# Making the joint matrix, the bias rows and the first four normalised tiles of the masked attention inside the graph stage

**Trace summary.** The page is one execution under the profiler, slowest core; times in us unless marked ns, Lnnn a source line. Parts: engine busy times, 40 slices in busy tenths (PEclk is TensorE's granted clock), DMA queues, the critical chain, the costliest instruction groups (busy, mean ns, idle before and its releaser), DMA issues. The chain is left out here.

```text
span 2814.1 us, 22878 instructions
## 1 busy us (share of the span) xinstructions
PE 2508.7 (89%) x7880; PEld 1102.7 (39%) x7880; DVE 2126.6 (76%) x2353; ACT 1523.3 (54%) x2453; POOL 383.9 (14%) x276
## 2 busy tenths in 40 slices
PE   5699989889997999989985789999999946999999
PEld 2244434444453434444442344444444422222224
DVE  3699999999956999999999566224334357999883
ACT  2899999999328999995997111111211212220212
POOL 0121112133201211332443100000000000000000
PEclk8799999999998999999997989999999978999999
DMA  3533211110002342222210241221431352011202
GB/s 112 189 112 108 69 33 37 41 39 29 25 19 82 86 131 80 62 68 68 66 34 15 63 135 60 72 78 60 135 105 62 118 203 90 1 46 46 83 9 82
DMA packets 145512, 207.88 MB, mean 74 GB/s; under 512 B 13960, under 2 KB 88584, under 8 KB 139880
## 3 DMA queue, kind: packets, MB, share of 16 engines
q1 hardware_dynamic: 145392, 206.38, 22.6%
HBM read 160.00 MB, written 46.33 MB: 73 GB/s over the span
## 5 line engine op out<-in xcount | busy, mean ns | idle before, releaser
L586 DVE SCALAR_TENSOR_TENSOR g_junk<-g_prob,g_next_trial 128x2048 uint8<-128x2048 f32 x462 | 1095.9, 2372 | 15.5
L693 ACT ACTIVATE g_junk_act<-g_prob,g_neg_trial 128x2048 uint8<-128x2048 f32 x175 | 350.2, 2001 | 3.2
L689 ACT ACTIVATE g_junk_act<-g_prob,g_neg_trial 128x2048 uint8<-128x2048 f32 x175 | 350.0, 2000 | 2.3
L1855 DVE SCALAR_TENSOR_TENSOR e_prob<-e_source,reach,edge 128x2048 f32<-128x2048 f32 (+1 forms) x160 | 298.5, 1921 | 42.1 <-PE e_acc L1886 14.4
L874 PE MATMUL g_psum<-g_B,g_late_room 128*128 128x512 f32 x512 | 245.0, 627 | 32.8 <-ACT g_late_room L631 23.4
L528 POOL TENSOR_SCALAR g_met_trial<-g_next_trial 128x4 f32<-128x4 f32 (+1 forms) x126 | 116.2, 922 | 1089.7 <-DVE g_next_trial L592 756.5
L1886 PE MATMUL e_acc<-e_prob,Wh 128*64 128x512 f32 x1024 | 231.1, 601 | 18.6 <-ACT Wh L1775 17.6
L874 PE MATMUL g_psum<-g_X,g_late_room 128*128 128x512 f32 x512 | 235.8, 608 | 9.7 <-ACT g_late_room L631 6.3
L1251 PE MATMUL t_psO<-V,t_PT 128*128 128x512 f32 x512 | 229.3, 596 | 4.7 <-ACT t_PT L1200 4.7
L529 POOL TENSOR_SCALAR g_next_trial<-g_next_trial 128x4 f32<-128x4 f32 (+1 forms) x126 | 228.4, 1813 | 9.0
L1236 PE MATMUL t_psL<-hT,qT 128*128 128x512 f32 x512 | 222.5, 592 | 3.9 <-DVE t_score L1155 2.4
(11 more groups left out here) (208 smaller groups left out, 3101.8 us busy)
## 6 DMA issues: line engine op xcount, KB each, us to landing
g_adj_T<-in_adj_t_dram SPq DMA_DIRECT2D x256, 128.0 KB, 2.3
g_late_room<-in_adj_dram SPq DMA_DIRECT2D x16, 1024.0 KB, 5.3
t_adj_rows<-in_adj_dram SPq DMA_DIRECT2D x16, 1024.0 KB, 8.2
t_adj_T<-in_adj_t_dram SPq DMA_DIRECT2D x16, 1024.0 KB, 6.1
y<-g_late_room SPq DMA_DIRECT2D x32, 256.0 KB, 3.1
g_row_in<-y SPq DMA_DIRECT2D x32, 256.0 KB, 2.8
e_source<-src SPq DMA_DIRECT2D x8, 1024.0 KB, 6.9
g_B<-in_x_dram SPq DMA_DIRECT2D x4, 1024.0 KB, 8.9
```

Of the source, the lines that this page charges most:

```text
L586: chain(nc.vector.scalar_tensor_tensor(out=junk[:, :], in0=row, scalar=at[:, m:m + 1], in1=row, op0=ALU.is_ge, op1=ALU.mult, accum_out=mas ...
L689: chain(nc.scalar.activation(junk_act[:, :], row, ACT.Sign, bias=neg_trial[:, :], accum_out=balance[:, :]))
L693: chain(nc.scalar.activation(junk_act[:, :], row, ACT.Relu, bias=neg_trial[:, :], accum_out=excess[:, :]))
L1855: nc.vector.scalar_tensor_tensor(out=tile_of(q, j, e), in0=source[:, p % 2, e, lo:hi], scalar=reach[:, j, h:h + 1], in1=edge[:, j, lo:hi], ...
```

**Starting point.**

| | us |
|---|---|
| median of 3 runs (2820.65 to 2825.95) | 2822.58 |
| the profiled execution | 2815.95 |
| its span in the trace | 2814.1 |
| TensorE busy (PE, 89%) | 2508.7 |
| VectorE busy (DVE, 76%) | 2126.6 |
| ScalarE busy (ACT, 54%) | 1523.3 |
| first load of the projection issued, at | 1606.92 |
| first score matmul of the attention, at | 1782.0 |

**Task.**

```python
h = jnp.maximum(_layernorm(x), 0.0)
x = x + _L0_gnn_ref(h, adj, ...)      # the graph stage
h = jnp.maximum(_layernorm(x), 0.0)
x = x + _L1_gnn_ref(h, adj, ...)      # projection, then masked attention
...
def _L0_gnn_ref(X, S, W1, W2, W3, U1_0, U1_1, U2_0, U2_1, gamma, beta):
    ...
    for s in range(2):
        A = _adj_from_feats(Xa, W1, W2, W3)   # softmax kept to the top 0.9 of its mass
        Xf = R @ Xf
        Xa = A @ Xa
        Z = Z + (Xf @ U1s[s] + Xa @ U2s[s])
    Y = X + Z
    return _layernorm(Y) * gamma + beta

def _L1_gnn_ref(sent_embed, adj_tensor, W_q, b_q, W_k, b_k, W_v, b_v):
    q = sent_embed @ W_q.T + b_q
    k = sent_embed @ W_k.T + b_k
    v = sent_embed @ W_v.T + b_v
    z = scale * (q @ k.T)
    spare_z = jnp.where(z * adj_tensor == 0.0, -10000.0, z * adj_tensor)
    return jax.nn.relu(softmax(spare_z, axis=1) @ v)
```

**Change tried.** The array `X` of the graph stage becomes `room`, which the whole program keeps. Once the last relation product of step two has read it, the joint matrix, `Wv`, the first group's normalised rows, `key_row`, `bv`, `gamma` and `beta` are put there, and the projection finds them. `Wq` and `Wk` are loaded into the room of `U`, the biases into that of `w31`, the first group's `Y` and `x` into two probability slots. The lists of the order gain these items and are otherwise as before:

- PE: `ku:1.0` between the matmuls of tile 10 and the transposes of tile 14, `jm:1.0` between the matmuls of tile 14 and the transposes of tile 11
- ACT: `ke:1.0` after `pt:1.14.3`; `je:1.0` before `xa:1.11`, `je:1.1` and `je:1.2` around `pt:1.12.2` and `pt:1.12.3`, `je:1.3` after `pt:1.13.1`; `sq:1.0` after `xa:1.13` and before `pt:1.15.0`, `sq:1.1` after `pt:1.15.3` and before `xa:1.15`
- SP: `wqk:1.0` after `ein:1.15`, `head:1.0` after `fout:1.15`, `first:1.0` after `oout:1.7`, `x1out:1.0` before `oout:1.15`

The rounds of the bisection, the masks and the adjacency loads stay where they were in the lists. In the projection the loads of `Y` and `x` get two rooms each, and the banks `psM` and `psV` become rings of three. Later stages use `room` in place of arrays of their own.

```diff
+def early_parts(room):
+    flat = room[:, :, :].rearrange("p n d -> p (n d)")
+    D, KT = room.shape[2], 4
+    wide = lambda n: flat[:, n * KT * D:(n + 1) * KT * D].rearrange("p (k d) -> p k d", k=KT)
+    row = lambda n: flat[:, 3 * KT * D + n * D:3 * KT * D + (n + 1) * D]
+    return (*(wide(n) for n in range(3)), *(row(n) for n in range(4)))
...
# graph_phase
-        X = sb("X", [P, NT, D])
+        X = room
...
+        joint, wv, h_first, key_row, bv, gamma, beta = early_parts(room)
+        wq, wk = U[:, 0, :, :], U[:, 1, :, :]
+        biases = w31[:, 0, 0:2 * KT]
+        bq, bk = biases[:, 0:KT], biases[:, KT:2 * KT]
+        y_first, x_first = (prob[:, 6 + n, :].rearrange("p (t d) -> p t d", t=T) for n in range(2))
...
# graph_phase, sync
+                elif what == "wqk":
+                    sp.wait_ge(s_filled, max(f_turn[kind, 0, tile] for kind in ("ue", "kq") for tile in range(NT)) + 1)
+                    for t, name in ((wq, "l1_wq"), (wk, "l1_wk")):
+                        sp.dma_start(t, io[name].rearrange("(k p) n -> p k n", p=P)).then_inc(qk_in, 16)
+                    for t, name in ((bq, "l1_bq"), (bk, "l1_bk")):
+                        sp.dma_start(t, io[name]).then_inc(qk_in, 16)
+                elif what == "head":
+                    sp.wait_ge(s_filled, f_turn["rel", 1, NT - 1] + 1)
+                    for t, name in ((gamma, "l0_gamma"), (beta, "l0_beta"), (bv, "l1_bv")):
+                        sp.dma_start(t, io[name].partition_broadcast(P)).then_inc(head_in, 16)
+                    sp.dma_start(wv, io["l1_wv"].rearrange("(k p) n -> p k n", p=P)).then_inc(head_in, 16)
+                elif what == "first":
+                    for tile in range(T):
+                        turn = y_turn["xa", 1, tile]
+                        sp.wait_ge(y_out[turn % 2], 16 * (turn // 2 + 1))
+                    sp.wait_ge(t_filled, t_turn["tr", 1, 6, CH - 1] + 1)
+                    sp.dma_start(y_first, tiled(y_dram)[:, 0:T, :]).then_inc(y_first_in, 16)
+                    sp.wait_ge(t_filled, t_turn["tr", 1, 7, CH - 1] + 1)
+                    sp.dma_start(x_first, tiled(io["x"])[:, 0:T, :]).then_inc(x_first_in, 16)
+                elif what == "x1out":
+                    sp.wait_ge(x1_ready, 1)
+                    sp.dma_start(tiled(x1_dram)[:, 0:T, :], x_first).then_inc(x1_out, 16)
+            sp.wait_ge(x1_out, 16)
+            sp.wait_ge(head_in, 64)
...
# graph_phase, vector, behind the list
+            dve.wait_ge(y_first_in, 16)
+            layer_norm_batch(nc, chain, y_first, y_first, stats, mv, rstd, sqrt_asked, sqrt_done, G, relu=False)
+            dve.wait_ge(head_in, 64)
+            chain.last_of([nc.vector.tensor_tensor(y_first[:, t, :], y_first[:, t, :], gamma, ALU.mult) for t in range(T)])
+            chain.last_of([nc.vector.tensor_tensor(y_first[:, t, :], y_first[:, t, :], beta, ALU.add) for t in range(T)])
+            dve.wait_ge(x_first_in, 16)
+            nc.vector.tensor_tensor(x_first, x_first, y_first, ALU.add).then_inc(x1_ready, 1)
+            dve.wait_ge(x1_ready, 1)
+            dve.wait_ge(s_filled, f_turn["rel", 1, NT - 1] + 1)
+            layer_norm_batch(nc, chain, x_first, h_first, stats, mv, rstd, sqrt_asked, sqrt_done, G + 1, relu=True)
...
# graph_phase, scalar
+                elif what == "ke":
+                    act.wait_ge(s_filled, f_turn["rel", 1, NT - 1] + 1)
+                    act.wait_ge(set_filled, 2)
+                    nc.scalar.activation(key_row, psL[0][:, 0:512], ACT.Copy, scale=attn_scale).then_inc(set_emptied, 1)
+                    nc.scalar.activation(query_bias[:, :], psL[0][:, 512:512 + KT], ACT.Copy, scale=attn_scale).then_inc(set_emptied, 1)
+                    nc.scalar.activation(both_biases[:, :], psL[0][:, 512 + KT:513 + KT], ACT.Copy, scale=attn_scale).then_inc(set_emptied, 1)
+                elif what == "je":
+                    act.wait_ge(set_filled, 3 + i)
+                    nc.scalar.copy(joint[:, i, :], psL[0][:, (i + 2) % 4 * 512:((i + 2) % 4 + 1) * 512])
+                elif what == "sq":
+                    layer_norm_sqrt(nc, act, rstd, sqrt_asked, sqrt_done, G + i)
...
# graph_phase, tensor
+                elif what == "ku":
+                    pe.wait_ge(qk_in, 64)
+                    pe.wait_ge(exp_done, STEPS * NT)
...
+                elif what == "jm":
+                    for m in range(KT):
+                        if m == 2:
+                            pe.wait_ge(set_emptied, 3)
+                        for k in range(KT):
+                            mm = nc.tensor.matmul(psL[0][:, (m + 2) % 4 * 512:((m + 2) % 4 + 1) * 512], wq[:, k, m * P:(m + 1) * P],
+                                                  wk[:, k, :], start=(k == 0), stop=(k == KT - 1))
+                        mm.then_inc(set_filled, 1)
...
# project_phase
-        rows, x_rows, h = sb("rows", [P, T, D]), sb("x_rows", [P, T, D]), sb("h", [P, 2, T, D])
+        y_room, x_room, h_room = sb("y_room", [P, 2, T, D]), sb("x_room", [P, 2, T, D]), sb("h_room", [P, T, D])
...
-        psM = [scope.enter_context(nc.psum_tensor(f"p_psM{b}", [P, 512], F32)) for b in range(4)]
-        psV = [scope.enter_context(nc.psum_tensor(f"p_psV{b}", [P, 512], F32)) for b in range(2)]
+        psM = [scope.enter_context(nc.psum_tensor(f"p_psM{b}", [P, 512], F32)) for b in range(RING)]
+        psV = [scope.enter_context(nc.psum_tensor(f"p_psV{b}", [P, 512], F32)) for b in range(RING)]
...
+        rows_of = lambda g: h_room[:, :, :] if g % 2 else h_first
...
# project_phase, sync
+            load(1)
+            load(2)
+            for g in range(1, G):
+                store(g)
+                if g + 2 < G:
+                    load(g + 2)
...
# project_phase, vector
+            terms(0)
+            for g in range(1, G):
...
+                layer_norm_batch(nc, chain, x_rows, rows_of(g), stats, mv, rstd, sqrt_asked, sqrt_done, 2 * g - 1, relu=True)
                 dve.sem_inc(h_ready, 1)
...
+                values(g - 1)
+                terms(g)
...
# project_phase, scalar
-            layer_norm_sqrt(nc, act, rstd, sqrt_asked, sqrt_done, 0)
-            set_up(0, 3)
-            layer_norm_sqrt(nc, act, rstd, sqrt_asked, sqrt_done, 1)
-            set_up(3, SET_UP)
-            act.wait_ge(m_emptied, SET_UP)
...
# project_phase, tensor
-            pe.wait_ge(w_in, 64)
-            for m in range(KT):
-                for k in range(KT):
-                    mm = nc.tensor.matmul(psM[m % 4][:, :], wq[:, k, m * P:(m + 1) * P], wk[:, k, :], start=(k == 0), stop=(k == KT - 1))
-                mm.then_inc(m_filled, 1)
...
-                pe.wait_ge(h_ready, g + 1)
+                if g:
+                    pe.wait_ge(h_ready, g)
...
-        adj_rows, score, void = sb("adj_rows", [P, 2, N]), sb("score", [P, 2, N]), sb("void", [P, N])
+        halves = room[:, :, :].rearrange("p n d -> p (n d)").rearrange("p (a b n) -> p a b n", a=2, b=2)
+        adj_rows, score, void = halves[:, 0], halves[:, 1], sb("void", [P, N])
```

More of the change, by code:

```diff
@@ L84, in build @@
         has_ones = hold("has_ones", [P, 1], I32)
-        used_sems = graph_phase(nc, io, ident, (y1_dram, y2_dram, b0_dram, c_dram, e_dram, q_dram, k_dram), y_dram, tiled)
+        room, query_bias, both_biases = hold("room", [P, NT, D]), hold("query_bias", [P, KT]), hold("both_biases", [P, 1])
+        used_sems = graph_phase(nc, io, ident, room, query_bias, both_biases,
+                                (y1_dram, y2_dram, b0_dram, c_dram, e_dram, q_dram, k_dram), y_dram, x1_dram, tiled)
         edge = hold("edge", [P, NT, N], U8)
@@ L108 @@
[L108 to L117, removed]
@@ L257 @@
+adj:1.13.3 adj:1.13.4 inf:1.13 inf:1.15 adj:1.13.5 fout:1.12 adj:1.13.6 adj:1.13.7 adj:1.15.0 adj:1.15.1 adj:1.15.2 adj:1.15.3
+adj:1.15.4 ino:1.6 fout:1.13 adj:1.15.5 adj:1.15.6 adj:1.15.7 ino:1.7 fout:1.15 head:1.0 ino:1.8 oout:1.6 ino:1.9 oout:1.7
+first:1.0 ino:1.10 oout:1.8 ino:1.14 oout:1.9 ino:1.11 oout:1.10 ino:1.12 oout:1.14 ino:1.13 oout:1.11 ino:1.15 oout:1.12
+oout:1.13 x1out:1.0 oout:1.15
 """,
@@ L343, in graph_phase @@
         c_in, e_in = sem("c_in"), sem("e_in")
+        qk_in, head_in, y_first_in, x_first_in = (sem(n) for n in ("qk_in", "head_in", "y_first_in", "x_first_in"))
+        set_filled, set_emptied, x1_ready, x1_out = (sem(n) for n in ("set_filled", "set_emptied", "x1_ready", "x1_out"))
         chain_s, act_chain = sem("chain"), sem("act_chain")
@@ L855, in _ @@
                     s_used += 1
+                elif what == "ku":
+                    pe.wait_ge(qk_in, 64)
+                    pe.wait_ge(exp_done, STEPS * NT)
+                    for k in range(KT):
+                        mm = nc.tensor.matmul(psL[0][:, 0:512], bk[:, k:k + 1].broadcast_to([P, P]), wq[:, k, :],
+                                              start=(k == 0), stop=(k == KT - 1))
+                    mm.then_inc(set_filled, 1)
+                    for m in range(KT):
```

(125 more changed lines are left out.)

326 lines of the change are left out of this document (148 added, 178 removed).

**Estimate beforehand.** TensorE was taken to stay the limit of the projection. Boundary -42, rings -3, square root +2, evictions +1 and restart +2 summed to -40 us, near 2782 us, between 2772 and 2794.

**After the run.** Change in run time: -1.6%.

The changed kernel takes 2778.56 us (median; 2778.15 to 2779.31), the kernel before 2822.58 us; the ratio is 0.9843 (95% interval 0.9823 to 0.9862), some 44 us less. A fourth execution of the kernel before took 4254.02 us, far from the other three, and is left out of its median. The profiled execution of the changed kernel took 2779.31 us, its span is 2777.5 us.

A forecast was written before the change was run, and what follows sets the result against it.

The forecast's parts named there:

- The preparation leaves the border: Between graph stage and projection: first transpose can start about 2 us after the stage begins, which removes 42 us.
- TensorE then stays the limit of the projection: Projection, per group of four tiles: TensorE needs about 32 us, VectorE's chain 16.3 us and some 6 us more.
- Deeper rings of banks spare 3 us of waits: Projection: the deeper rings spare perhaps 3 us of waits for banks.
- The joint matrix in TensorE's idle stretch costs nothing net: Late graph stage: 14.0 us of TensorE work fills 10.49 us of idling and a slow stretch, costing about nothing net.
- ScalarE's square root ahead of the last tile's copies: Graph stage's last tile: ScalarE answers the square root, with a table load, before the copies; about 2 us lost.
- ScalarE's bias evictions hold back the last bisection: Late graph stage: ScalarE's bias evictions hold the last bisection back 1 us.
- TensorE restarts at the lower clock: After the boundary into the projection: TensorE's restart at the lower clock costs 2 us.
- The step that was left out of the sum: Graph stage's in-order load queue: 2 MB of weight loads, some 8 us, hold up the adjacency parts.
- the mechanism that was feared: Graph stage: step two's bisection starts late, the last tile stalls, over 40 us lost, about 2830 us; slower 0.03.

**Why the prediction was right, and where steps of it were off.**

The main cause of the outcome: before the change TensorE started its first transpose of the projection 43.85 us after the stage's first load, after the change 0.04 us after it, and nothing that the change put into the graph stage cost nearly as much. The prediction said 2782 us (2772 to 2794) and faster; 2778.56 us was measured, against 2822.58 us before.

- **The preparation leaves the border, -42 us.** Right: the gap between the first load and the first transpose fell by 43.8 us. Two chains stood there, the norms of the first four tiles on VectorE and the weights, joint matrix and bias rows on TensorE, and both had to leave. The first matmul against the joint matrix needs both; it came 48.1 us after the first load before the change and comes 4.1 us after it now. With the norms put back alone it came after 30.0 us and the kernel took 2800.5 us; with the joint matrix and bias rows put back alone it came after 33.2 us and the kernel took 2805.22 us. Against the 2821.45 us of the kernel before beside these two runs, each half alone saves 21 and 16 us; the whole saves 44 us against its own 2822.58 us.
- **TensorE then stays the limit of the projection.** Right: behind the first transpose the values' matmuls waited for nothing (0.0 us), and the joint products 2.7 us as before.
- **Deeper rings of banks spare 3 us of waits.** The step was off: more was spared, and little of it by the rings. The stretch from the first transpose to the first score matmul became 6.0 us shorter (131.2 to 125.2), 5.0 of it the waits ahead of the values' matmuls. But with the old banks put back (four for the joint products, two for the values) those waits came to only 0.9 us, and the kernel took 2779.58 us, the same within the spread of its runs. The first and longest wait, 2.27 us, had come from a VectorE that itself had waited 9.24 us for the bias rows, and went with them. The other two fell from 1.36 to 0.45 us each with the old banks; VectorE's changed order, banks emptied ahead of the sums for the keys' bias term, may have a part in that, and no run shows it alone.
- **The joint matrix in TensorE's idle stretch costs nothing net.** Right: it took 13.90 us where 10.49 us were idle, and the first matmul of the tile behind it started 7.55 us after the start of the mask that the tile needs (1541.89 - 1534.34), before the change 8.91 us (1536.07 - 1527.16). The clock was only part of the reason. The transposes behind the joint matrix started 1.1 us later against that mask than before and took 1.04 us and not 1.97; in both traces the matmul then waited for copies by ScalarE, which came 2.35 us after the end of the transposes, before 3.90 us. So the joint matrix went into a wait for ScalarE. The matmuls themselves took 5.40 us and not 6.30.
- **ScalarE's square root ahead of the last tile's copies, +2 us.** The step is right, its size too small. The copies start 2.11 us after the start of the eviction ahead of them (1593.12 - 1591.01); with the early norms taken out it was 0.58 us (1587.33 - 1586.75). That is 1.5 us. TensorE meanwhile idled 1.98 us and not 0.46 us, and its next eight records took 5.40 us at a granted clock of 0.55, and not 3.70 us at 1.00: another 1.7 us. From the mask of the last tile to the projection's first load it was 28.66 us in the changed kernel, 29.44 us when run again and 25.54 us without the early norms, so 3.1 to 3.9 us. That the kernel before had 26.79 us, only 1.9 us less, is chance: its transposes for this tile started 5.69 us after the start of the mask, those of the changed kernel 4.35 us, and over all traces it is 4.21 to 5.70 us. The table load in front of the square root took 1.28 us, began 0.02 us after the eviction ahead of it had ended, and the square root followed at once. The Trainium skill, page "ScalarE: Activation LUTs", section "What ACT_TABLE_LOAD costs", puts a switch at about 1.28 us of load and 1.38 us of drain; the load agrees, a drain is not to be seen in this timeline.
- **ScalarE's bias evictions hold back the last bisection, +1 us.** No such loss shows: the three took 0.60, 0.18 and 0.19 us, back to back, but with them in place and only the loads of the weights moved, the masks of the single tile of each step (tile 15) were 767.15 us apart, before the change 767.22 us. No run took them out alone.
- **TensorE restarts at the lower clock, +2 us.** It did, but it added next to nothing in most traces. After 4.75 or 4.76 us of idling the stage's first transposes ran at a granted clock of 0.50 (1615 to 1617 us), the lower of the two levels, 1.2 GHz; from the first transpose to the first joint product it was 4.04 us, in the second group of tiles 3.09 us (1649.78 - 1646.69); before the change that first stretch took 4.25 us as well (1655.02 - 1650.77). The first joint products then took 14.00 us (full speed) in four of the traces and 16.52 us in a fifth, that of the old banks, whose work up to there was the changed kernel's; against the second group the restart cost some 1.0 us in the four and 3.8 us in the fifth. The Trainium skill, page "TensorE: Matmul & The Clock Gate", section "Part 1: The HAM clock gate (the "warmup" mystery)", calls the number of slow matmuls at a start variable from run to run of one kernel; the fifth trace fits that, while the changed kernel's own two traces both show 14.00 us.
- **The step that was left out of the sum.** The loads of Wq and Wk were named as the way to a slower kernel, with 8 us, but priced at nothing in the likeliest case. They cost 2 to 5 us. Issued ahead of the adjacency parts of step two's first relation product, on the one in-order queue, they made that product wait 1.6 to 2.2 us for a part, and in two of four traces run on slower (12 records in 7.11 us and not 5.42); the scores behind it came late, and step two's bisection with them. The time between the masks of tile 15 in the two steps was 767.2 us before the change, 771.3 and 772.3 us in the changed kernel, and 769.1 and 770.5 us in two other runs with these loads at the same place. With the loads moved to a place where the queue was waiting for TensorE, it was 767.15 us again and the kernel took 2774.86 us; with a second set of them behind the first it was 781.15 us and the kernel took 2789.22 us. The rest of the mechanism that was feared, a stall of the last tile by tens of us, did not come.

That the sum came within 4 us of the measurement is in part luck. For rings and restart together the prediction counted -1 us, and the stretch that holds them became 6.0 us shorter. For square root and evictions it counted +3 us, and from the first of the two masks to the projection's first load the graph stage became 7.0 us longer (5.1 + 1.9). The two misses nearly cancel.

What stays open: the two traces differ by 36.6 us, the timed medians by 44.0. The profiled execution of the kernel before took 2815.95 us, 6.6 us less than the median of its timed runs, that of the changed kernel 2779.31 us, near its own. And behind the first score matmul, where the order of work is unchanged, the trace before has 1032.1 us, the traces of the changed kernel 1037.2 and 1037.6, the others 1034.0 to 1038.3; there the granted clock was 0.90 after and 1.00 before in one stretch of TensorE's work (2280 to 2310 and 2320 to 2350 us). Of the 5.1 us, 1.7 lie in the second set of score matmuls (15.70 us, before 14.00). Whether the new place of the arrays has a part in that, no run here shows.

**What to carry to other kernels.**

At a border between stages, look for every chain that ends at the first useful instruction of the next stage, on each engine; taking away one of two chains bought here 16 or 21 us, both together 44. Put early loads where the issuing queue waits anyway: 2 MB ahead of parts that a product needs next cost 2 to 5 us far from where they were used, as the stage had no slack behind that product. Before crediting a deeper ring with a wait that vanished, put the old ring back: here 4.1 of the 5.0 us stayed away without it.

**What had not been expected.**

A delay of one product at 1005 us travelled through 580 us of a stage in which VectorE and ScalarE bisect: a second set of the same loads lengthened the wait for the adjacency part from 1.6 to 10.55 us, 9 us more, and the mask at the end of the stage came 10 us later. And the idle stretch in the graph stage had more room than its 10.49 us: the joint matrix was 3.4 us longer, but the transposes behind it ran at a higher clock, and the matmuls after them waited for ScalarE in any case. The square root cost as much again through TensorE's clock, 1.7 us, as through ScalarE's own time, 1.5 us: in the six traces with the square root TensorE idled 1.98 to 2.13 us there and ran its next eight records in 5.40 us, in the two without it 0.46 us and 3.70 us.
